# Low sums on another engine, narrow sums in another tensor, and a reordered start in a fused attention and feed-forward kernel

## What was changed

- The last wide block's low sums (`sums_lo` at b == HALVES) are made by VectorE; those of the other blocks stay on GpSimd.
- The narrow block's high and low sums are both in oT_lo (high in its second half, low in its first) instead of the high ones in r_sb. ScalarE waits for attention(11) before it writes them, and no longer for the store of xhatT and for logits(10). VectorE makes the low ones behind `take_logits(10)` instead of ahead of it.
- At the start: Wq and Wk have a semaphore each, and the x loads from the second on are issued once Wq has landed. VectorE normalises pair 0 ahead of the statistics of tiles 2 and 3; `prep_lo(0)` goes ahead of the norm of pair 1, and the statistics of tiles 4 and 5 ahead of `prep_lo(1)`. GpSimd's first group norm goes ahead of `xn_rest(0)`.
- `prep_turn` and `prep_hi` of pairs 2 to 12 are in the odd steps instead of the even ones before them, and `prep_lo` follows in the even step behind.

```diff
-        o_narrow = [s[:, 0:KC * B].rearrange("p (k q) -> p k q", k=KC) for s in (r_sb, oT_lo)]
+        o_narrow = [oT_lo[:, at:at + KC * B].rearrange("p (k q) -> p k q", k=KC) for at in (KC * B, 0)]
...
@@ sync
-            sp.dma_start(wqk[0], Wq.rearrange("(k p) d -> p k d", p=P)).then_inc(wqk_in, 16)
-            sp.dma_start(wqk[1], Wk.rearrange("(k p) d -> p k d", p=P)).then_inc(wqk_in, 16)
+            sp.dma_start(wqk[0], Wq.rearrange("(k p) d -> p k d", p=P)).then_inc(wqk_in[0], 16)
+            sp.dma_start(wqk[1], Wk.rearrange("(k p) d -> p k d", p=P)).then_inc(wqk_in[1], 16)
+
+            sp.wait_ge(wqk_in[0], 16)
             load_x(1)
             load_x(2)
...
@@ gpsimd
+            group_norm(0)
             xn_rest(0)
-            group_norm(0)
             group_norm(1)
             xn_rest(1)
...
-                if u == 3 and b == HALVES:
-                    sums_lo((b - 3) // 2)
...
@@ tensor
-            pe.wait_ge(wqk_in, 32)
+            for i in range(2):
+                pe.wait_ge(wqk_in[i], 16)
...
-                if s % 2 == 0 and 2 + s // 2 < UNITS:
+                if s % 2 == 1 and 2 + s // 2 < UNITS:
                     prep_turn(2 + s // 2)
...
@@ scalar
             def last_sums_hi():
                 act.wait_ge(values_done, ALL)
-                act.wait_ge(xhatT_stored, 32 * 11)
-                act.wait_ge(logits_ready, 11)
+                act.wait_ge(attn_ready, 2 * 12)
...
-                    if 2 + s // 2 < UNITS:
-                        prep_hi(2 + s // 2)
+                if s % 2 == 1 and 2 + s // 2 < UNITS:
+                    prep_hi(2 + s // 2)
...
@@ vector
+            def sums_lo(blk):
+
+                dve.wait_ge(attn_ready, 4 * blk)
+                for k in range(KC):
+                    dve.wait_ge(o_hi_out, KC * blk + k + 1)
+                    lo(o_wide[1][:, k], o_sum[:, k], o_wide[0][:, k]).then_inc(o_split, 1)
...
             first_stats(0)
+            first_norm(0)
             statistics(2)
             statistics(3)
-            first_norm(0)
             first_stats(1)
+            prep_lo(0)
             first_norm(1)
-            prep_lo(0)
...
+            statistics(4)
+            statistics(5)
             prep_lo(1)
-            for m in range(4, 8):
-                statistics(m)
+            statistics(6)
+            statistics(7)
             query_lo(0, 0)
...
-                if s % 2 == 1 and 2 + s // 2 < UNITS:
-                    prep_lo(2 + s // 2)
+                if s % 2 == 0 and s >= 2 and 1 + s // 2 < UNITS:
+                    prep_lo(1 + s // 2)
...
+                if u == 3 and b == HALVES:
+                    sums_lo((b - 3) // 2)
...
             moments(11)
+            take_logits(10)
             last_sums_lo()
-            take_logits(10)
             residual(12)
```

More of the change, by code:

```diff
@@ L192, in prep_ps @@
             return ps.rearrange("p (k b) -> p k b", k=KC)
-        wqk_in = sem("wqk_in")
+        wqk_in = [sem(f"wqk_in{i}") for i in range(2)]
         wv_in = sem("wv_in")
@@ L1262, in _ @@
                 .then_inc(a_split, 1)
+            statistics(4)
+            statistics(5)
             prep_lo(1)
-            for m in range(4, 8):
-                statistics(m)
+            statistics(6)
+            statistics(7)
             query_lo(0, 0)
-            for m in range(8, 10):
-                statistics(m)
+            statistics(8)
+            statistics(9)
             query_lo(0, 1)
-            for m in range(10, 12):
-                statistics(m)
+            statistics(10)
+            statistics(11)
             def maximum(b):
```

## What the kernel has to compute

```python
h = layernorm(x)                         # no gain, no bias
q, k, v = h @ Wq.T, h @ Wk.T, h @ Wv.T
scores = where(adj.T, q @ k.T, -1e30)
attn = where(adj.T, softmax(scores, axis=1), 0.0)
x = x + attn @ v
h = layernorm(x)
probs, idx = top_k(softmax(h @ router_w.T), 2)      # a pick counts if its rank in the expert is below 256
y = gelu(h @ w1.T + b1, approximate=False) @ w2.T + b2
x = x + y * sum(kept probs)
```

## Baseline

| | |
|---|---|
| time, median of 3 runs | 724.61 us (723.06 to 724.67) |
| the profiled execution's own time | 724.07 us |
| its span | 722.3 us |
| TensorE busy | 701.1 us (97%) |
| VectorE busy | 507.3 us (70%) |
| ScalarE busy | 341.2 us (47%) |
| GpSimd busy | 345.8 us (48%) |
| mean granted clock of TensorE | 0.993 |

### One profiled run, no edit

The page is one execution under the profiler, slowest core; times in us unless marked ns, Lnnn a source line. Parts: engine busy times, 40 slices in busy tenths (PEclk is TensorE's granted clock), DMA queues, the critical chain, the costliest instruction groups (busy, mean ns, idle before and its releaser), DMA issues.

```text
span 722.3 us, 11442 instructions
## 1 busy us (share of the span) xinstructions
PE 701.1 (97%) x4062; PEld 608.8 (84%) x4062; DVE 507.3 (70%) x959; ACT 341.2 (47%) x636; POOL 345.8 (48%) x336
## 2 busy tenths in 40 slices
PE   5899999999999999999999999999989899999998
PEld 4668888888888888888888888889978799999998
DVE  5996676767676688778788787778775444465645
ACT  2656444444443444434534344444565546465563
POOL 3769475745747365753847465663876200000000
PEclk9999999999999999999999999999999899999999
DMA  8011101120111102120111102112132722222111
GB/s 274 22 29 34 52 20 43 34 84 23 31 56 64 44 20 73 34 78 22 37 45 63 58 19 74 33 45 74 59 103 75 245 89 74 88 75 88 59 44 45
DMA packets 32073, 45.70 MB, mean 63 GB/s; under 512 B 3984, under 2 KB 17040, under 8 KB 32016
## 3 DMA queue, kind: packets, MB, share of 16 engines
q1 hardware_dynamic: 32016, 44.97, 19.4%
HBM read 31.33 MB, written 13.63 MB: 62 GB/s over the span
## 4 chain that ended last, share of the span: by engine, by line
PE 86%; DVE 4%; issue 3%; POOL 3%; DMA 1%; ACT 1%; SPq 1%; POOLq 0%; DVEq 0%; ACTq 0%
PE attn_ps L632 13%; PE attn_ps L633 13%; PE attn_ps L634 13%; PE score_ps L632 12%; PE score_ps L634 12%; PE score_ps L633 12%; POOL pT_lo L568 2%; DVE ring L1181 1%; PE qr_ps L765 1%; PE qr_ps L767 1%; PE qr_ps L766 1%; DMA xhatT_out<-r_sb 1%; PE max_ps L632 1%; PE shift_ps L632 1%; PE shift_ps L634 1%
## 5 line engine op out<-in xcount | busy, mean ns | idle before, releaser
L568 POOL TENSOR_TENSOR pT_lo<-ring,pT_hi 128x512 fp32r<-128x512 f32 x163 | 211.2, 1302 | 196.8 <-ACT ring L990 196.6
L989 ACT ACTIVATE pT_hi<-ring 128x512 fp32r<-128x512 f32 x169 | 106.2, 628 | 245.3 <-DVE ring L1286 219.0
L1181 DVE SCALAR_TENSOR_TENSOR ring<-edges_sb,score_ps 128x512 f32<-128x512 uint8 x169 | 115.7, 684 | 107.5 <-PE score_ps L634 99.2
L632 PE MATMUL score_ps<-qT_hi,xnT_hi 128*128 128x512 f32 (+1 forms) x470 | 169.0, 360 | 2.0 <-DVE ring L1181 1.4
L634 PE MATMUL score_ps<-qT_hi,xnT_lo 128*128 128x512 f32 (+1 forms) x470 | 166.7, 355 | 0.0
L633 PE MATMUL score_ps<-qT_lo,xnT_hi 128*128 128x512 f32 (+1 forms) x470 | 166.6, 354 | 0.0
L632 PE MATMUL attn_ps<-pT_hi,xn_hi 128*128 128x512 f32 (+1 forms) x364 | 142.5, 391 | 1.5 <-POOL pT_lo L568 1.5
L633 PE MATMUL attn_ps<-pT_lo,xn_hi 128*128 128x512 f32 (+1 forms) x364 | 137.3, 377 | 0.0
L634 PE MATMUL attn_ps<-pT_hi,xn_lo 128*128 128x512 f32 (+1 forms) x364 | 137.0, 376 | 0.0
L632 PEld LDWEIGHTS score_ps<-qT_hi,xnT_hi 128*128 128x128 f32 x470 | 89.1, 190 | 17.8 <-issue 4.1
L990 ACT ACTIVATE ring<-ring 128x512 f32<-128x512 f32 x169 | 104.1, 616 | 0.0
(11 more groups left out here) (198 smaller groups left out, 1045.3 us busy)
## 6 DMA issues: line engine op xcount, KB each, us to landing
edges_sb<-in_edges SPq DMA_DIRECT2D x26, 256.0 KB, 2.7
xhatT_out<-r_sb SPq DMA_DIRECT2D x26, 256.0 KB, 2.4
edges_sb<-in_edges SPq DMA_DIRECT2D x13, 320.0 KB, 2.9
x<-in_x SPq DMA_DIRECT2D x13, 256.0 KB, 2.8
x_out<-x SPq DMA_DIRECT2D x13, 256.0 KB, 2.0
qT_hi<-xhatT_out SPq DMA_DIRECT2D x13, 256.0 KB, 2.6
qT_lo<-xhatT_out SPq DMA_DIRECT2D x13, 256.0 KB, 3.0
ring<-x_out SPq DMA_DIRECT2D x13, 256.0 KB, 4.9
```

The costliest lines, as they stand in the source:

```text
L568: g.tensor_tensor(pT_lo[:, h % 3], slot(h), pT_hi[:, h % 3], ALU.subtract).then_inc(probs_split, 1)
L632: pe.matmul(out_ps, lhs[0], rhs[0], start=start, stop=False)
L989: a.activation(pT_hi[:, h % 3], slot(h), ACT.Exp, scale=1 / TINY).then_inc(exp_hi_out, 1)
L1181: v.scalar_tensor_tensor(out=slot(s), in0=edges_here, scalar=1.0, in1=score_ps[s % 2][:], op0=ALU.subtract, op1=ALU.add).then_inc(masked, 1)
```

## Measured

Change in run time: -1.6%.

The changed kernel takes 712.27 us (median of 4 runs, 711.73 to 712.45); the kernel before takes 723.84 us in the 4 runs that it is compared with (722.45 to 724.67). The ratio is 0.9841, 95% interval [0.9822, 0.9860]: 11.6 us less. The span of the profiled execution is 710.4 us, where it was 722.3 us.

What follows compares the result with a forecast made beforehand. TensorE, busy for 97% of the span, was the bound, so time could only come from its idle places and lower clock: 2.6 + 3.2 + 4.7 + 1.5 = 12.0 us, less 2; 724.6 - 10.0 = 714.6 us, range 711.5 to 719.0.

Steps and rivals of the forecast that it cites:

- Gap ahead of attention(10), 2.6 us: Last wide block: VectorE makes the low sums before TensorE comes to attention(10), so its 2.6 us wait goes.
- Gap ahead of attention(12), 3.2 us: Narrow block: high sums in oT_lo no longer wait for the store of r_sb, so the 3.2 us go.
- Clock, 4.7 us: Stretches behind both attention gaps: if the gaps close, TensorE should not fall to the lower clock, 4.7 us saved.
- Start, 1.5 us: Kernel start: Wk lands perhaps 1.5 us earlier, first norm and group norm come earlier; counted as 1.5 us.
- take some of the gain back: Start: the x loads behind Wq start 2 us later, which takes back some of the gain.
- group norm, forecast 2 us earlier: Start: the group norm, which ends at 18.05 us, comes about 2 us earlier.
- handed on evenly from 20 to 45 us: From 20 to 45 us VectorE sets the pace with unchanged work and hands on the start's gain, 1.5 us.
- New waits, 2 us: Whole kernel: 2 us taken off the summed gain for waits that come up behind the removed ones.
- starve the narrow block: Opposite case, with late x loads: VectorE's extra 1.4 us starves the narrow block's values; about 727 us, slower 0.03.

Runs made afterwards that it cites:

- The executions with only the end changed: The kernel before with only the narrow block's sums moved to oT_lo: 716.82 us, ratio 0.9904.

## Afterwards

### Why the prediction was right, and which terms were off

The prediction was 714.6 us (711.5 to 719.0), the measured time 712.3 us. It was a sum of 12.0 us less 2 us for new waits; the main cause of what was measured is what it named: three times in which TensorE stood idle became shorter or went (6.7 us became 5.5 us, 3.2 us and 2.6 us went), and the low clock behind two of them, 4.7 us in the profiled execution, went too.

- **Gap ahead of attention(10), 2.6 us: right.** VectorE makes the two low sums in 1.29 us (GpSimd 1.3 to 1.7 us each, behind other work) and is done 0.8 us before TensorE comes. TensorE does not wait for them any more. With this part alone the kernel took 718.87 us against 723.72 us. A rival remedy was not tried: the high sums were there at 537.3 us, and GpSimd made the low ones only behind a probability split. Had it made them first, its 2.9 us for both would have ended at about 540.3 us, close to when TensorE was free (540.2 us); this is an estimate from the trace of the kernel before. So the order on GpSimd may matter as much as the engine.
- **Gap ahead of attention(12), 3.2 us: right, and the largest part with its clock.** The cause is ScalarE's wait for a store of the router's operands on a busy queue, because the narrow sums used their tensor: SyncE issued the store at 563.0 us behind reads of x_out, it took 5.84 us to land, and the high sums were written at 569.66 us. Some 0.3 us of the gap came from VectorE taking logits(10) behind the low sums, which the change also turned round. With this part alone the kernel took 716.82 us against 723.72 us; the whole change with the wait for that store put back had a gap of 2.4 us there again, and took 716.97 us instead of 712.27 us (timed apart; the span is 3.8 us longer). In the changed kernel the low sums end at 562.55 us, 0.3 us before attention(12) starts.
- **Clock, 4.7 us: right in kind and for the execution it was read from, too large for the median.** From trace to trace the products behind the two gaps took 1.6 + 3.1 = 4.7 us less. But that is one execution of the kernel before, whose mean clock was 0.993. Executions of that kernel differ: with a mean clock of 0.990 or 0.991 it took 725.24 to 725.77 us, with 0.997 or 0.998 720.98 to 721.74 us, and twice, with 1.000, 719.66 and 720.28 us. Against about 720.0 us at full clock its median of 723.84 us holds 3.8 us of low clock. The changed kernel was at 0.999 to 1.000 in all four runs. What is left, 720.0 - 712.3 = 7.7 us, is about the 2.6 + 3.2 + 1.8 us = 7.6 us of the gaps and the start, before anything is taken off for new waits. That idle TensorE is what brings the low clock was shown by filling most of the gap ahead of attention(12) with products whose result nobody reads: 3.5 us less, though TensorE did more, and the clock from 566 to 576 us was 1.00 instead of 0.75. Part of the 3.5 us can be luck with the earlier gap, behind which the clock was 1.00 too; the clock behind the filled gap is not touched by that. The Trainium skill has the direction, in "TensorE: Matmul & The Clock Gate", section "Part 1: The HAM clock gate": "the default state is throttled, and activity releases the throttle". The trace agrees: in the kernel before, attention(12) starts after 3.2 us of idle time, and its products start every 0.21 us instead of every 0.12 us, the lower of the two levels (1.2 instead of 2.4 GHz, granted clock 0.50), until about 577 us.
- **Start, 1.5 us: right in size (1.8 us; with the start alone 721.34 us against 723.72 us), wrong in one step.** The prediction held that issuing the x loads behind Wq would take some of the gain back. It takes next to nothing back and is most of the gain: the load of tiles 2 and 3 is issued 2.1 us later (4.29 instead of 2.22 us), but VectorE starts on it 0.3 us earlier (7.08 instead of 7.36 us; 7.42 us with the start alone). With x issued at once and all else changed, Wk landed 1.15 us later and the kernel took 713.46 instead of 712.27 us. In the eight profiled executions the first product starts at 5.5 to 5.8 us with this wait (three) and at 6.6 to 7.1 us without it (five). The other 0.6 us of the start, from the order of VectorE, GpSimd and the transpositions, was not taken apart. The group norm, forecast 2 us earlier, ended 1.4 us earlier (16.66 instead of 18.05 us). In the kernel before TensorE waited 1.0 us for the xhat that ScalarE makes behind it; in the changed kernel, where the transposition also comes a step later, it does not. Nor was the gain handed on evenly from 20 to 45 us: it grew to 2.7 us at the first turning of the maximum (44.72 against 42.02 us), was 2.1 us at the first value product and 1.8 us at the last wide block's sums.
- **New waits, 2 us: mis-sized.** This deduction rested on no row. From 520 to 570 us TensorE waits 1.8 us for probabilities (1.1 us for GpSimd's, 0.7 us for VectorE's), where it waited 0.9 us from 530 to 580 us before; that is 0.9 us. The extra 1.3 us of VectorE did not starve the narrow block.

The 2.3 us between forecast and measurement are made up of 1.1 us of this deduction, 0.3 us of the start and 0.8 us of the kernel before itself (723.84 us in four runs, where the forecast began at 724.6 us), less 0.9 us of the clock. That leaves about 1.0 us that is not accounted for.

The three parts measured alone add up to 2.4 + 4.9 + 6.9 = 14.2 us, more than the whole 11.6 us, though the intervals (the last two are some 1.7 us wide on each side) allow less. The likely reason is clock time counted more than once. Gaps and start are 7.6 us of the 14.2 us, which leaves 6.6 us of low clock where the kernel before holds some 3.8 us; that excess of 2.8 us is about the difference. The executions with only the end changed show how: all four had a mean clock of 0.998 or 1.000, so they were mostly without the low clock behind the gap that they kept, too. This is worked out from the times, not shown by a run of its own.

### What to carry to other kernels

Where one engine is busy for 97% of the span, look for its few gaps, ask which wait ended last in each, and then read the granted clock of the stretch behind: here two gaps of 5.8 us together cost another 3.8 us in slower products. An operand that borrows memory from a tensor with a pending store inherits the wait for that store. At the start, hold back what is needed later until an early transfer has landed, if the first product waits for a load: here the x loads waited for Wq, and Wk, which ended the wait, came about 1.2 us earlier.

### What the runs showed of the hardware that was not expected

- The same idle gap of 2.6 us ahead of attention(10) was followed by a granted clock of 0.88 and 0.83 (from 536 to 546 us) in two profiled executions, and by 1.00 in two others, of kernels that are alike around that gap. Executions of the kernel before differ by up to 6 us (719.66 to 725.77 us), and the longer ones have the lower mean clock (1.000 down to 0.990). Nine runs of the two kernels without either gap had a mean clock of 0.999 or 1.000. What decides whether a given gap brings the low clock was not tried.
- A transfer issued later was there no later: while 4.99 MB were under way in the first 22 us in both kernels, a pause of 2 us in issuing brought Wk 1.3 us forward (first product at 5.46 instead of 6.72 us), and VectorE started on the next x load at 7.08 us instead of 7.36 us.
